# Routing of a vision tower's expert layer in two groups, with an eight-largest instruction, counted places and split gathers

**Profiler page.** The page is one execution under the profiler, slowest core; times in us unless marked ns, Lnnn a source line. Parts: engine busy times, 40 slices in busy tenths (PEclk is TensorE's granted clock), DMA queues, the critical chain, the costliest instruction groups (busy, mean ns, idle before and its releaser), DMA issues. The chain is left out here.

```text
span 631.6 us, 13144 instructions
## 1 busy us (share of the span) xinstructions
PE 540.3 (86%) x4392; PEld 472.8 (75%) x4392; DVE 445.8 (71%) x1070; ACT 252.0 (40%) x560; POOL 252.0 (40%) x235
## 2 busy tenths in 40 slices
PE   3499989984799895788888667999999999999897
PEld 2499989874365464566666547999999999999885
DVE  2778878763587574378899656876968869688343
ACT  2224344430477562124433425362533625435132
POOL 2033323344698770133443353444635446354000
PEclk9789999997799897789999757999999999999999
DMA  5508586879657766711110002404224032220044
GB/s 171 160 15 119 126 121 120 119 91 120 111 72 96 94 89 84 180 35 39 42 36 24 26 12 79 133 3 134 66 66 132 3 130 66 66 66 1 25 127 129
DMA packets 138847, 52.60 MB, mean 83 GB/s; under 512 B 111544, under 2 KB 133308, under 8 KB 138812
## 3 DMA queue, kind: packets, MB, share of 16 engines
q1 hardware_dynamic: 136304, 50.10, 38.6%
q10 hardware_dynamic: 2508, 2.05, 1.1%
HBM read 37.99 MB, written 14.14 MB: 83 GB/s over the span
## 5 line engine op out<-in xcount | busy, mean ns | idle before, releaser
L1259 POOL TENSOR_TENSOR w_lo<-w2s,w_hi 128x256 fp32r<-128x256 f32 x64 | 55.0, 860 | 101.4 <-ACT w_hi L1243 101.4
L1290 DVE TENSOR_TENSOR hidden_lo<-hidden,hidden_hi 128x288 fp32r<-128x288 f32 x128 | 83.8, 659 | 0.0
L1217 PE MATMUL bank<-xin_hi,w_hi 128*128 128x288 f32 x256 | 77.1, 301 | 3.7 <-DVE xin_lo L1277 3.7
L1230 PE MATMUL bank<-hidden_hi,w_hi 128*128 128x288 f32 x256 | 76.8, 300 | 2.8 <-POOL w_lo L1259 1.9
L1217 PE MATMUL bank<-xin_hi,w_lo 128*128 128x288 f32 x256 | 76.7, 299 | 0.0
L1217 PE MATMUL bank<-xin_lo,w_hi 128*128 128x288 f32 x256 | 76.6, 299 | 0.0
L1230 PE MATMUL bank<-hidden_hi,w_lo 128*128 128x288 f32 x256 | 75.4, 295 | 0.0
L1230 PE MATMUL bank<-hidden_lo,w_hi 128*128 128x288 f32 x256 | 75.4, 294 | 0.0
L223 POOL TENSOR_TENSOR Kbd<-mk,Kc 128x1152 f32<-128x1152 f32 x32 | 67.8, 2151 | 18.1 <-ACT Kc L663 15.8
L1249 ACT ACTIVATE hidden<-bank 128x288 f32<-128x288 f32 x128 | 52.8, 412 | 38.7 <-PE bank L1217 29.0
L1287 DVE CAST hidden_hi<-hidden 128x288 fp32r<-128x288 f32 x128 | 55.6, 434 | 14.1 <-ACT hidden L1249 13.3
(11 more groups left out here) (138 smaller groups left out, 1347.7 us busy)
## 6 DMA issues: line engine op xcount, KB each, us to landing
w1s<-in_L_ffn_w SPq DMA_DIRECT2D x8, 1024.0 KB, 5.0
w2s<-in_L_ffn_w SPq DMA_DIRECT2D x8, 1024.0 KB, 5.5
xraw<-in_x SPq DMA_DIRECT2D x30, 216.0 KB
v_scratch<-vs SPq DMA_DIRECT2D x11, 216.0 KB
q_scratch<-qs SPq DMA_DIRECT2D x22, 108.0 KB, 4.5
k_scratch<-ks SPq DMA_DIRECT2D x22, 108.0 KB, 6.5
cN<-c_scratch SPq DMA_DIRECT2D x11, 216.0 KB
qst<-q_scratch SPq DMA_DIRECT2D x8, 288.0 KB, 4.4
```

What stands on the lines that cost most here:

```text
L1217: last = nc.tensor.matmul(bank[j][:, 0:HS], w1p[a][:, k, m * P:(m + 1) * P], xp[b][:, k, n * HS:(n + 1) * HS], start=(k == 0 and (a, b) == ...
L1230: last = nc.tensor.matmul(bank[4 + 2 * f + n][:, 0:HS], w2p[a][:, m, f * P:(f + 1) * P], hp[b][:, m, n * HS:(n + 1) * HS], start=(m == 0 a ...
L1259: nc.gpsimd.tensor_tensor(w2p[1][:, m], w2s[:, m], w2p[0][:, m], ALU.subtract).then_inc(s_w2l, 1)
L1290: nc.vector.tensor_tensor(part_of(1, i - 1), hf[(i - 1) % 4][:], part_of(0, i - 1), ALU.subtract).then_inc(s_hl, 1)
```

**Starting point.**

| | before |
|---|---|
| median of 3 runs | 633.16 us (628.45 to 635.72) |
| the profiled execution | 634.33 us, span 631.6 us |
| PE busy (share of the span) | 540.3 us (86%) |
| DVE busy | 445.8 us (71%) |
| ACT busy | 252.0 us (40%) |
| POOL busy | 252.0 us (40%) |
| granted TensorE clock, mean | 0.932 of full speed |

**Task.**

```python
h = tok(x, W, b)
h = h + attention_and_norm(layernorm(h), ...)
n = layernorm(h)
probs = softmax(n @ gate_w)                         # (64, 36, 8)
top_p, top_idx = top_k(probs.transpose(0, 2, 1), 9) # the nine best tokens of each expert
xin = take_along_axis(n[:, None], top_idx[..., None], axis=2)
y = gelu(xin @ w1) @ w2                             # per expert, 256 -> 1024 -> 256
out = h + scatter_add(y * top_p[..., None], top_idx)
```

**Change tried.** The routing is done for two groups of units (units 0 to 5, units 6 to 10) and no longer unit by unit. For a group, one softmax is done for all its tiles; the probabilities are turned so that each row holds one tile's expert with 36 tokens of three images; VectorE's `max` gives the eight largest of each, and the ninth is found by counting those that are at least the eighth and taking the largest of the rest. Tokens above the ninth and tokens equal to it are marked, the marks are turned back, and two products with triangular and block masks count each token's place. The normalized tokens are kept (in `x1b`), split into a high and a low float32r part, and gathered by two float32r products each. Units 0 to 5 are gathered at steps 8 to 13, units 6 to 10 behind all steps. The loops of the third stage are unrolled. The first expert's weights are split in its early steps. In the expert stage the halves are 324 and 252 columns, half 0 runs ahead of half 1 in both layers, and the next expert's tokens are split in the middle of the vector work. The first two weight tiles of the combine are loaded at the expert stage's start.

```diff
+NT = 2 * NU
+GU = (NU + 1) // 2
+GROUPS = (range(0, GU), range(GU, NU))
+HS = (2 * GU * TS, SLOTS - 2 * GU * TS)
...
+                    def low_rows(j):
+                        pool.wait_ge(s_x2h, j + 1)
+                        if j >= 2:
+                            pool.wait_ge(s_xin, 2 * j - 2)
+                        nc.gpsimd.tensor_tensor(x2l[j % 2][:], x1b[:, 2 * j:2 * j + 2, :], x2h[j % 2][:],
+                                                ALU.subtract).then_inc(s_x2l, 1)
+
+                    def weighted(t):
+                        pool.wait_ge(s_Sm, t + 1)
+                        if t >= 4:
+                            pool.wait_ge(s_st, t - 3)
+                        nc.gpsimd.tensor_tensor(SP[t % 4][:], Sm[t % 4][:].bitcast(F32),
+                                                pr[:, t, :].unsqueeze(2).to_broadcast([TT, E, TS]), ALU.mult).then_inc(s_SP, 1)
...
-                    def compare(j, par, u, op, dst, done):
-                        dve.wait_ge(S["Bp_done"], j * 2 + u + 1)
-                        nc.vector.tensor_tensor(dst[:, u], B_ps[u][0:TT, 0:E * N].rearrange("p (e t) -> p e t", e=E),
-                                                pr[par][:, u, :].unsqueeze(2).to_broadcast([TT, E, N]), op).then_inc(S[done], 1)
...
+                    def choose(g):
+                        n = columns(g)
+                        Rg, ag, rg, tg = R[0:n], atl[0:n], rest[0:n], top8[0:n]
+                        dve.wait_ge(s_R, g + 1)
+                        for c in range(3):
+                            nc.vector.max(tg[:, c, :], Rg[:, c, :]).then_inc(s_top, 1)
+                        dve.wait_ge(s_top, 3 * g + 3)
+                        eighth = tg[:, :, 7]
+                        nc.vector.tensor_tensor(ag, Rg, eighth.unsqueeze(2).to_broadcast([n, 3, N]), ALU.is_ge).then_inc(s_ge, 1)
...
+                        for k, op in enumerate((ALU.is_gt, ALU.is_equal)):
+                            nc.vector.tensor_tensor(marks[0:n, k], Rg, ninth[0:n].unsqueeze(2).to_broadcast([n, 3, N]),
+                                                    op).then_inc(s_mark, 1)
...
+                    for s in range(NU + 3):
+                        if s < NU:
+                            residual(s)
+                        if s in (GU, NU):
+                            softmax_shift(s // NU)
+                        if s == GU + 2:
+                            number(0)
+                        for j in gathered_at(s):
+                            one_hot(2 * j)
+                            one_hot(2 * j + 1)
+                        if s in (GU + 1, NU + 1):
+                            choose(s // NU)
+                        if s < NU:
+                            stream(s)
+                        if s in (GU, NU):
+                            softmax_divide(s // NU)
+                        if s < NU:
+                            shift(s)
+                    number(1)
+                    for j in LATE:
+                        one_hot(2 * j)
+                        one_hot(2 * j + 1)
...
+                    def gather(j):
+                        for t in (2 * j, 2 * j + 1):
+                            pe.wait_ge(s_Sm, t + 1)
+                            pe.wait_ge(s_x2h, j + 1)
+                            pe.wait_ge(s_x2l, j + 1)
+                            if t >= 2:
+                                pe.wait_ge(s_xc, t - 1)
                             for h in range(KD):
+                                for part in (x2h, x2l):
+                                    last = nc.tensor.matmul(x_bank(t)[:, h * E * TS:(h + 1) * E * TS],
+                                                            part[j % 2][:, t % 2, h * P:(h + 1) * P],
+                                                            Sm[t % 4][:].rearrange("p e s -> p (e s)"),
+                                                            start=(part is x2h), stop=(part is x2l))
+                            last.then_inc(s_xin, 1)
...
-                        for m in range(KH):
-                            for n in range(2):
+                        for n in range(2):
+                            pe.wait_ge(s_xl, e * 2 + n + 1)
+                            for m in range(KH):
...
-                        for f in range(KD):
-                            for n in range(2):
+                        for n in range(2):
+                            for f in range(KD):
```

More of the change, by code:

```diff
@@ L42 @@
 M_BLK = M_ID + P
-M_I36 = M_BLK + TT
-M_LOW = M_I36 + N
-M_IOTA = M_LOW + N
+M_LOW = M_BLK + TT
+M_IOTA = M_LOW + TT
 M_M8 = M_IOTA + TS
@@ L811, in build @@
[L811 to L826, removed]
+            gm, gs, gr = (sb(ctx, n, [TT, 2 * GU]) for n in ("gm", "gs", "gr"))
@@ new lines, in build @@
+            prod = sb(ctx, "prod", [TT, 2, GC])
+            Sm = [sbr(ctx, f"Sm{k}", [TT, E, TS]) for k in range(4)]
+            SP = [sb(ctx, f"SP{k}", [TT, E, TS]) for k in range(4)]
+            x2h = [sbr(ctx, f"x2h{k}", [TT, 2, D]) for k in range(2)]
+            x2l = [sbr(ctx, f"x2l{k}", [TT, 2, D]) for k in range(2)]
+            o_ps, x2T_ps, cT_ps = bank[0], bank[1], bank[2]
+            g_ps = bank[3][0:TT, 0:NT * E]
+            pt_ps = bank[4][0:GC, 0:TT]
+            mT_ps = bank[4][0:TT, TT:TT + 2 * GC]
@@ new lines, in build, with columns, of_group, first_columns @@
+            cnt_ps = bank[4][0:TT, TT + 2 * GC:TT + 4 * GC]
+            st_ps = bank[7][0:TT, 0:2 * TT]
+            low_of, blk_of = mk[0:TT, M_LOW:M_LOW + TT], mk[0:TT, M_BLK:M_BLK + TT]
+            def columns(g):
+                return len(GROUPS[g]) * 2 * E
+            def of_group(t, g):
+                return t[:, 2 * GROUPS[g][0]:2 * GROUPS[g][-1] + 2, :]
+            def first_columns(t, g):
+                return t[:, 0:len(GROUPS[g]) * 2]
+            def gathered_at(s):
+                if s < GU + 2:
+                    return []
+                return [s - GU - 2] if s <= NU + 2 else []
@@ L828, in build, with x_bank, slots_of @@
+            LATE = range(NU - GU + 1, NU)
+            def x_bank(t):
+                return bank[5 + t % 2]
+            def slots_of(t):
+                return min(TS, SLOTS - t * TS)
             with nc.Block() as block:
@@ L841, in _ @@
                     sp.wait_ge(s_cst[1], (AU // 2 - 1) * CST)
-                    def body(i, par, uses):
-                        if isinstance(i, int) and i == 1:
+                    for i in range(NU - 2):
+                        if i == 1:
                             sp.wait_ge(s_cst[1], AU // 2 * CST)
-                        if not (isinstance(i, int) and i >= NU - 2):
-                            sp.wait_ge(S["c_turned"], i + 1)
-                            load_contexts(sp, i + 2, par)
@@ L855, in norms @@
[L855 to L884, removed]
@@ L898, in stats @@
-                        between(2)
-                        dve.wait_ge(S[name + "_ag"], (i + 1) * 2)
-                        nc.vector.tensor_scalar(ve[:], mv[:, :, 1], LN_EPS, None, ALU.add).then_inc(S[name + "_ve"], 1)
+                            nc.vector.bn_aggr(mv[:, u, :], st[:, u, :]).then_inc(ag, 1)
+                        dve.wait_ge(ag, (i + 1) * 2)
+                        nc.vector.tensor_scalar(ve[:], mv[:, :, 1], LN_EPS, None, ALU.add).then_inc(var, 1)
                     def residual(i):
-                        dve.wait_ge(S["o_done"], (i + 1) * 2)
+                        dve.wait_ge(s_o, (i + 1) * 2)
@@ new lines, in softmax_divide @@
+                    def softmax_divide(g):
+                        n = len(GROUPS[g]) * 2
+                        dve.wait_ge(s_gexp, g + 1)
+                        nc.vector.tensor_reduce(gs[:, 0:n], ge[:, 0:n, :], AX, ALU.add).then_inc(s_gsum, 1)
+                        dve.wait_ge(s_gsum, g + 1)
+                        nc.vector.reciprocal(gr[:, 0:n], gs[:, 0:n]).then_inc(s_grec, 1)
+                        dve.wait_ge(s_grec, g + 1)
+                        nc.vector.tensor_tensor(of_group(pr, g), ge[:, 0:n, :], gr[:, 0:n].unsqueeze(2).to_broadcast([TT, n, E]),
+                                                ALU.mult).then_inc(s_p, 1)
@@ new lines, in number @@
+                    def number(g):
+                        n = columns(g)
+                        dve.wait_ge(s_cnt, g + 1)
+                        nc.vector.tensor_tensor(prod[:, :, 0:n], mT[:, :, 0:n], cnt_ps.rearrange("p (k n) -> p k n", k=2)[:, :, 0:n],
+                                                ALU.mult).then_inc(s_prod, 1)
+                        dve.wait_ge(s_prod, g + 1)
+                        nc.vector.tensor_tensor(of_group(slot, g).rearrange("p t e -> p (t e)"), prod[:, 0, 0:n], prod[:, 1, 0:n],
+                                                ALU.add).then_inc(s_slot, 1)
@@ new lines, in high_w1_first, with exponent_of, copy_rows @@
+                    def high_w1_first(q):
+                        act.wait_ge(s_w1, 16)
```

(159 more changed lines are left out.)

472 lines of the change are left out of this document (199 added, 273 removed).

**Effect.** The kernel now needs 1.2% more time.

The change made the kernel slower: a median of 641.97 us (632.85 to 662.59, 20 runs) against 629.37 us (627.55 to 635.72, 20 runs), ratio 1.0124 with a 95% interval of 1.0095 to 1.0153. The ratio is nearer to one than the quotient of the medians because it leaves out executions of the changed kernel that fell far above its quickest ones.

The account below looks back on a forecast made before the run. VectorE was taken to pace the third stage's steady part (busy 41.72 of 45 us). Experts starting near 370 instead of 380 us gain 10 us, token splits 2, combine weights 1 or 2: sum 13 us, so 620 us, range 607 to 634.

Parts of the forecast that it names:

- The tail: Between the last unit and the experts: 12 us for the second group's chain, then 21 us for about seven units' gathers.
- the chain's 12 us: Behind the last unit: second group's softmax, eight largest and places, some ten hand-offs, estimated at 12 us.
- The 3 us per unit: Gathers left behind the chain: GpSimd's subtraction of 1.46 us, two weightings and ScalarE's copies, some 3 us each.
- Eleven units at 6.7 us: Third stage: units without routing cost about 6.7 us each, three with a gather 1.5 us more; end near 337 us.
- the 6.9 us of a unit without routing: Unit 0 of the kernel before, no routing beside it: 6.9 us, held by projections, two layer norms and hand-offs.
- Experts and combine: After the third stage: 2 us gained from earlier token splits, 1 or 2 us from the earlier combine weight load.
- The strongest way to the other side: Late gathers don't overlap, about 5.5 us per unit over four engines, and unequal halves stall the experts: 642 us.
- A chance of 0.10 for slower: Whole kernel: the chance given to its becoming slower by over 1%.

**Why the prediction was wrong.**

I forecast 620 us, faster by 13 us, and the kernel became slower by 1.2%.

**The main cause** of the longer time is the stretch behind the last unit's norm. The change moved work there: a chain of softmax, eight-largest search, marks and places for the second group, and the gathers of most units. In the trace it takes 44.6 us, where the kernel before needed 26.3 us from its last unit to the experts: 18.3 us more, against 1.5 us won in the units and 4.3 us behind. In a variant with the group operations placed behind the norms in each queue, and with products of constants, whose results nobody reads, put into TensorE's gaps, the units fell to 78.9 us, and the kernel was still no faster than before (ratio 0.9971): that stretch took 47.8 us, in part through the products of constants themselves. Moving three units' gathers from there into the norm steps took 13.1 us off it for 2.6 us in the steps (ratio to the kernel before 0.9801; 1.4 of the 13.1 us are one unit's products of constants, which went too).

Against the forecast two terms failed, the units by 15 us and this stretch by 12 us.

**The tail,** as predicted, was 12 us of chain and 21 us for seven units, 33 us. The mechanism was named, and its size was wrong: 20.4 and 24.3 us, in which nine units were gathered, two of them within the chain. The term that failed is the chain's 12 us, taken as hand-offs alone. In the queues gathers of the first group stand between its steps: the softmax's result waited 2.7 us behind one that itself waited for GpSimd. With these put behind the chain, in the variant above, it took 15.5 us instead of 24.9, about 1.6 us of that from the products of constants. The 3 us per unit came out as 3.5 (24.3 us for seven). What sets them stays open: two units wait 2.56 us each for the low part of the split rows, which GpSimd subtracts, and in the next four units TensorE, at a granted clock of 0.55, and GpSimd are both over 90% busy. Part is the split of the rows: without it, chain and gathers of the variant took 6.6 us less, though the granted clock in the chain was higher as well.

**Eleven units at 6.7 us** (78 us with the gathers) was the other failed step: they took 93.1 us, nearly the 94.6 of before. I took the 6.9 us of a unit without routing as the price of each. (The last unit's shift in the kernel before came at 353.8 us, and not near 356 as I wrote; the sum does not rest on it.) Two things that I had not put in the sum ate most of the 15 us:

- *Queue order, 6 to 8 us.* The eight-largest search of the first group stood ahead of unit 7's norm in VectorE's queue (units are counted from 0), and VectorE stood still for 6.18 us: the search waited for rows that TensorE turned behind two projections which themselves wait for norms. With the same operations behind the norms the last five units took 40.2 us instead of 47.8, at a granted clock of 0.78 in both; with products of constants in both kernels, 39.8 instead of 45.7. I had counted the group operations as work, and not as waits in front of other work.
- *The clock, 3 to 7 us.* With the routing gone, TensorE has more of its time in gaps (busy 28.78 of 38.85 us in units 1 to 5; 37.94 of 45.00 in the steady units before), and in unit 2 it ran at half its clock (granted clock 0.50, the 1.2 GHz level). VectorE then waits for the projections: units of 9.3 and 10.4 us at 0.68 and 0.50, and 6.4 us at 1.00. With products of constants put into the gaps units 1 to 5 took 31.8 us instead of 38.8; but another trace, with the same operations in these units and no such products, has 35.0 us. The kernel as a whole was not shown faster with them (1.0088 times the time before, against 1.0124 without). The Trainium skill, in "TensorE: Matmul & The Clock Gate", section "HAM oscillation — how this bites in real kernels", describes a kernel in which each short burst of products is followed by a wait for a DMA and the next burst starts cold again. The trace agrees in part: the wait here is for ScalarE's norm (2.12 us in unit 2), and with the same TensorE operations unit 4 ran at 1.00.

With both mended the units took 78.9 us, what I had predicted for the kernel as it stood.

**Experts and combine:** 3 to 4 us were predicted, and 4.3 us came (251.5 to 247.2 us). Which part brought how much was not measured alone.

**The strongest way to the other side** (late gathers that don't overlap, 5.5 us for each unit, and stalls in the experts: 642 us) had the place right. That it hit the time is in part luck: it kept the units at 78 us, its tail came to 12 + 7 * 5.5 = 50.5 us where 44.6 were measured, and the experts became shorter instead of stalling. A chance of 0.10 for slower left little room for two terms, the price of a unit and the chain, that no row of a kernel with group operations supported.

**What to carry to other kernels.**

In a software pipeline, batching work into groups saves instructions, but all that hangs on the last group moves behind the pipeline, where nothing hides it: count the units left behind it, and the hand-offs, before counting instructions saved. Place a long chain of hand-offs behind the work of the step in every queue that runs in order, and move whatever is ready early into the steps. When VectorE work is removed from a stage whose TensorE share is modest, look at the granted clock: here TensorE, with more gaps between its products, ran some of the units at half its clock. Products of constants bring the clock back, but in front of a critical hand-off they cost time of their own.

**What the hardware showed that was not expected.**

Operations of VectorE became longer while GpSimd ran an elementwise operation on large tiles. Timeline of the changed kernel (start, duration, engine, line):

```profile
257.50 0.88 DVE L943 SCALAR_TENSOR_TENSOR hb<-n,rsA,hb 108x256 f32<-108x256 f32 x2
...
263.80 1.27 POOL L875 TENSOR_TENSOR w_lo<-w1s,w_hi 128x512 fp32r<-128x512 f32 x1
263.94 1.80 DVE L943 SCALAR_TENSOR_TENSOR hb<-n,rsA,hb 108x256 f32<-108x256 f32 x2
...
327.04 0.68 DVE L1016 TENSOR_TENSOR Sm<-slot,mk 108x216 fp32r<-108x216 f32 x2
...
334.79 1.26 POOL L891 TENSOR_TENSOR x2l<-x1b,x2h 108x512 fp32r<-108x512 f32 x1 [4.23 <-ACT x2h L1088]
334.88 2.05 DVE L1016 TENSOR_TENSOR Sm<-slot,mk 108x216 fp32r<-108x216 f32 x2
```

The pair of stream updates takes 0.88 us alone and 1.80 us when the first expert's weight split runs beside it, as it does in units 1 to 4; the pair of one-hot operations takes 0.68 and 2.05 us. The Trainium skill, in "SBUF — State Buffer", section "SBUF: two separate sides", says that a VectorE operation with two inputs in SBUF and a GpSimd operation that reads SBUF share a port pair, held for a whole instruction by whichever starts first. The trace agrees: the longer operations start just behind GpSimd's (263.94 behind 263.80 us, 334.88 behind 334.79 us). The weight split was moved there by the change; its share of the loss, at most about 0.9 us in each of four units, was not tested alone.
